# Repeated spectra in two row groups, the values' bias moved into the residual, wide head sums and new instruction orders in a fused attention and expert kernel

### What is the reference?

```python
def attention(query, key, value, ...):        # 16 heads of 8 features
    Q, K, V = query @ Wq + bq, key @ Wk + bk, value @ Wv + bv      # context cut to 56
    corr = irfft(rfft(Q) * conj(rfft(K)))     # along the tokens
    w, idx = top_k(corr.mean(over a head's features), 4)
    w = softmax(w)
    rolled = V shifted along the tokens by idx
    return (sum over k of w[k] * rolled[k]) @ Wo + bo

def experts(x, ...):                          # 8 experts, 512 hidden units
    logits = x @ Wr + br
    weights = softmax(logits where among the top 2, else -inf)
    h = gelu(x @ W1[e] + b1[e]);  out[e] = h @ W2[e] + b2[e]
    return sum over e of weights[e] * out[e]

x = x + tanh(g_xattn) * attention(layernorm(x), ctx, ctx, ...)
x = x + tanh(g_ffn) * experts(layernorm(x), ...)
```

### What does the change do?

- The repeated spectra of a half are made in one call: the tables of the two quarters have their ones in different rows (0 to 63 and 64 to 127), so each product now uses 64 rows only, and the two quarters' products alternate between two row groups of TensorE.
- The bias of the values is no longer a product that opens the values' bank. As the weights of a head sum to 1, bv @ Wo is added to the attention's output instead: one product makes it, VectorE adds it times the gate to the shared row, and GpSimd's residual waits for that.
- The head sums write 116 columns for three of four tiles instead of 16.
- The filler tile is 128 columns wide instead of 512 and is read as a broadcast column; there are 10 filler products instead of 11.
- The order of the lists of all engines changes, and some waits move from functions into the list.

```diff
-FILLERS = 11
+FILLERS = 10
-        filler = sb("filler", [D, 512], BF16)
+        filler = sb("filler", [D, D], BF16)
...
             def keep_busy(k, into):
                 for _ in range(k):
-                    pe.matmul(bank[:, into, :], filler[:, 0:D], filler[:, :], start=True, stop=True)
+                    pe.matmul(bank[:, into, :], filler[:, :], filler[:, 0:1].broadcast_to([D, 512]), start=True, stop=True)
             def values(half):
-                open_projection(2, half, HT)
-                pe.matmul(bank[:, half, 0:HS], wa_sb[:, 2, :], cf[:, half, :], start=False, stop=True,
-                          skip_group_check=True).then_inc(v_proj, 1)
+                pe.matmul(bank[:, half, 0:HS], wa_sb[:, 2, :], cf[:, half, :], start=True, stop=True).then_inc(v_proj, 1)
+            def bias_of_values():
+                pe.matmul(bank[0:PT, 7, QT * D:3 * D], tb[:, B_BV:B_BV + 1].broadcast_to([D, PT]), wa_sb[:, 3, :],
+                          start=True, stop=True).then_inc(bias_mm, 1)
             def head_sums(half, q):
...
-                    mm = pe.matmul(bank[0:PS, 4 + half, i * NH:(i + 1) * NH], qk[:, half, i * PS:(i + 1) * PS],
-                                   tb[:, B_SUM:B_SUM + NH], start=(i == 0), stop=(i == HT - 1), skip_group_check=True)
+                    width = NH if i == HT - 1 else PS
+                    mm = pe.matmul(bank[0:PS, 4 + half, i * D:i * D + width], qk[:, half, i * PS:(i + 1) * PS],
+                                   tb[:, B_SUM:B_SUM + width], start=(i == 0), stop=(i == HT - 1), skip_group_check=True)
-            def repeated(half, q):
-                if q == 0:
-                    pe.wait_ge(wown_ok, half + 1)
+            def repeated(half):
+                pe.wait_ge(wown_ok, half + 1)
                 for j in range(QT):
-                    mm = pe.matmul(bank[:, 2 + q, j * PS:(j + 1) * PS], tc[:, q * QT + j, :],
-                                   wown[:, half, :, :].rearrange("p n f -> p (n f)"), start=(j == 0), stop=(j == QT - 1),
-                                   skip_group_check=True)
-                mm.then_inc(wrep, 1)
+                    for q in range(2):
+                        rows = slice(64 * q, 64 * q + 64)
+                        mm = pe.matmul(bank[:, 2 + q, j * PS:(j + 1) * PS], tc[rows, q * QT + j, :],
+                                       wown[rows, half, :, :].rearrange("p n f -> p (n f)"), start=(j == 0), stop=(j == QT - 1),
+                                       skip_group_check=True, tile_position=(64 * q, 0))
+                        if j == QT - 1:
+                            mm.then_inc(wrep[q], 1)
# VectorE
+            def attention_bias():
+                ve.wait_ge(bias_mm, 1)
+                ve.wait_ge(pool, 1)
+                ve.scalar_tensor_tensor(out=shared[:, 0:D], in0=bank[0:PT, 7, QT * D:3 * D], scalar=tanh_g[0:PT, 0:1],
+                                        in1=shared[:, 0:D], op0=ALU.mult, op1=ALU.add).then_inc(bias_ok, 1)
...
             times_keys(1, 0)
+            scores(1, 0)
             inverted_a = inverse_sum(0, summed_a)
-            scores(1, 0)
+            attention_bias()
+            own_columns(0, inverted_a)
             times_keys(1, 1)
-            own_columns(0, inverted_a)
             scores(1, 1)
             weighted(0, 0)
             output_spectra(0, 0)
             weighted(0, 1)
+            output_spectra(0, 1)
             replaced(1)
-            output_spectra(0, 1)
# GpSimd
             gp.wait_ge(pool, 1)
+            gp.wait_ge(bias_ok, 1)
             residual(0, 0)
# ScalarE
             normalise(attended_tokens, 1, 2)
+            lead(1, 0)
+            lead(1, 1)
             gated(1, 0)
-            lead(1, 1)
             lead_of_tokens(0)
             gated(1, 1)
# TensorE
             keep_busy(FILLERS, 3)
+            context_spectra(0)
             pe.wait_ge(dc_ok, 1)
             pe.wait_ge(in_rows, 16)
-            open_projection(1, 4, HT)
-            context_spectra(0)
...
+            repeated(0)
             head_sums(1, 0)
-            pe.wait_ge(in_tc, 16)
-            repeated(0, 0)
             head_sums(1, 1)
-            repeated(0, 1)
+            pe.wait_ge(xres_ok, 2)
+            pe.wait_ge(v_ok, 2)
+            add_residual(0, 1)
+            output_products(0, 0)
+            correlations(1)
             add_residual(0, 0)
-            correlations(1)
-            output_products(0, 0)
```

More of the change, by code:

```diff
@@ L55 @@
 TAB_B = B_EVEN + 2
+B_BV = TAB_B
 P_B2, P_B1, P_WR = 0, E, E + E * HC
@@ L99, in build @@
         back = sb("back", [PT, 2, HT, D])
-        tb = sb("tb", [D, TAB_B])
+        tb = sb("tb", [D, TAB_B + 1])
         tc = sb("tc", [D, HT + 1, D])
         wa_sb = sb("wa_sb", [D, 4, D])
-        rows_sb = sb("rows_sb", [1, 3, D])
+        rows_sb = sb("rows_sb", [1, 2, D])
         shared = sb("shared", [PT, D + E])
@@ L191, in build @@
         wraw_ok, wt_mm, wt_ok = sem("shift_weights"), sem("shift_weights_transposed"), sem("shift_weights_t_in_sbuf")
-        ws_mm, wown_ok, wrep = sem("weight_spectra"), sem("weight_spectra_in_their_columns"), sem("weight_spectra_repeated")
+        ws_mm, wown_ok = sem("weight_spectra"), sem("weight_spectra_in_their_columns")
+        wrep = [sem("weight_spectra_repeated_0"), sem("weight_spectra_repeated_1")]
         of_mul, of_ok = sem("weights_times_values"), sem("output_spectra")
@@ L195, in build @@
         tanh_ok, xres_ok = sem("gates_ready"), sem("residual_with_bias")
+        bias_mm, bias_ok = sem("bias_of_values"), sem("attention_bias")
         xt_mm, xth_ok, xt_ok = sem("x2_transposed"), sem("x2_lead"), sem("x2_split")
@@ L206, in build @@
         sum_ok, stored = sem("sum_complete"), sem("stored")
-        XN_BY_VECTOR = ((0, 0), (0, 1), (0, 2), (0, 5), (0, 7), (1, 0), (1, 1), (1, 3), (1, 5), (1, 7), (1, 4))
-        XN_BY_SCALAR = ((0, 3), (0, 6), (0, 4), (1, 2), (1, 6))
-        LAST_TILES = {(0, 0, 0): ((xn_v, 2),), (0, 0, 1): ((xn_v, 3), (xn_s, 1)), (0, 1, 0): ((xn_v, 4), (xn_s, 3)), (0, 1, 1): ((xn_v, 5),), (1, 0, None): ((xn_v, 8), (xn_s, 4)), (1, 1, None): ((xn_v, 11), (xn_s, 5))}
+        XN_BY_VECTOR = ((0, 1), (0, 0), (0, 2), (0, 5), (0, 7), (1, 1), (1, 3), (1, 0), (1, 7), (1, 4), (1, 5))
+        XN_BY_SCALAR = ((0, 3), (0, 4), (0, 6), (1, 2), (1, 6))
+        LAST_TILES = {(0, 0, 0): ((xn_v, 2),), (0, 0, 1): ((xn_v, 3), (xn_s, 1)), (0, 1, 0): ((xn_v, 4), (xn_s, 2)), (0, 1, 1): ((xn_v, 5), (xn_s, 3)), (1, 0, None): ((xn_v, 8), (xn_s, 4)), (1, 1, None): ((xn_v, 11), (xn_s, 5))}
         HI_BY_VECTOR = ((0, 0), (2, 0), (1, 1), (3, 1))
@@ L374, in _ @@
             gp.wait_ge(lead_s, 2)
-            rest(0, 1)
+            rest(0, 1, 0)
+            rest(0, 1, 1)
+            rest(0, 1, 2)
+            invert(1, 0)
+            rest(0, 1, 3)
             gp.wait_ge(in_we[1], 16)
@@ L378, in _ @@
             rest(1, 0)
-            invert(1, 0)
             gp.wait_ge(lead_s, 4)
-            rest(1, 1)
+            rest(1, 1, 0)
+            rest(1, 1, 1)
+            rest(1, 1, 2)
+            invert(1, 1)
+            rest(1, 1, 3)
             gp.wait_ge(in_we[2], 16)
             lead(2, 0)
[L384 to L388, removed]
+            rest(2, 0)
             lead(2, 1)
@@ L463, in head_sums @@
                 act.wait_ge(heads, half + 1)
-                src = bank[0:PS, 4 + half, 0:HT * NH].rearrange("p (i h) -> p i h", h=NH)
+                src = tiled(bank[0:PS, 4 + half, 0:HT * D])[:, :, 0:NH]
                 for n in range(2):
@@ L515, in _ @@
             take(kf, 0, 4)
-            x_spectra(0, 0)
-            x_spectra(0, 1)
             take_swapped(kf, 0, 4, 1)
             take_negated(kf, 0, 4, 1, k_ok)
+            x_spectra(0, 0)
             context_spectra(1)
-            normalise(tokens, 0, 6)
+            x_spectra(0, 1)
             normalise(tokens, 0, 4)
-            lead(0, 0)
             act.wait_ge(in_g, 16)
             act.activation(tanh_g[:, :], g_sb[:, :], ACT.Tanh).then_inc(tanh_ok, 1)
+            lead(0, 0)
+            normalise(tokens, 0, 6)
+            x_spectra(1, 0)
+            x_spectra(1, 1)
             act.wait_ge(k_proj, 2)
             take(kf, 1, 5)
+            exponentials(0)
             take_swapped(kf, 1, 5, 1)
+            take_negated(kf, 1, 5, 1, k_ok)
             lead(0, 1)
[L530 to L533, removed]
+            weights_turned(0)
             act.wait_ge(v_proj, 1)
             take(vf, 0, 0)
-            lead(1, 0)
-            weights_turned(0)
             take_swapped(vf, 0, 0, 0)
+            take_negated(vf, 0, 0, 0, v_ok)
             act.wait_ge(v_proj, 2)
             take(vf, 1, 1)
-            take_negated(vf, 0, 0, 0, v_ok)
             take_swapped(vf, 1, 1, 0)
@@ L547, in _ @@
             gated(0, 1)
+            weights_turned(1)
+            attended(0, 0)
             act.wait_ge(wrc_mm, 1)
             act.copy(wrc[:, :], bank[:, 4, 0:E]).then_inc(wrc_ok, 1)
```

(95 more changed lines are left out.)

### What did one profiled run look like?

The page is one execution under the profiler, slowest core; times in us unless marked ns, Lnnn a source line. Parts: engine busy times, 40 slices in busy tenths (PEclk is TensorE's granted clock), DMA queues, the critical chain, the costliest instruction groups (busy, mean ns, idle before and its releaser), DMA issues.

```text
span 115.9 us, 1756 instructions
## 1 busy us (share of the span) xinstructions
PE 109.9 (95%) x578; PEld 93.7 (81%) x578; DVE 84.2 (73%) x174; ACT 81.6 (70%) x120; POOL 72.8 (63%) x74
## 2 busy tenths in 40 slices
PE   5999999999899999999999999999999999999960
PEld 2488677658578988999899999999999999999950
DVE  1473667869679998685986398787688836878891
ACT  0437986359479668977888868888778887788900
POOL 1113488813888603999999999999999422405500
PEclk9999999999999999999999999999999999999999
DMA  3999400130050050198095000300400030000004
GB/s 77 261 275 404 175 0 6 38 146 0 0 181 3 6 181 0 26 314 325 4 332 152 20 0 22 136 0 3 158 0 6 37 121 0 0 0 0 3 0 158
DMA packets 4223, 10.34 MB, mean 89 GB/s; under 512 B 837, under 2 KB 1590, under 8 KB 4214
## 3 DMA queue, kind: packets, MB, share of 16 engines
q1 hardware_dynamic: 3442, 9.65, 24.5%
q10 hardware_dynamic: 772, 0.59, 2.0%
HBM read 9.75 MB, written 0.49 MB: 88 GB/s over the span
## 4 chain that ended last, share of the span: by engine, by line
PE 88%; ACT 4%; DVE 3%; POOL 2%; issue 1%; DVEq 0%; POOLq 0%
PE bank L1072 34%; PE bank L1096 33%; PE bank L918 4%; PE bank L943 2%; PE bank L922 2%; PE bank L934 2%; PE bank L960 2%; POOL wel L343 2%; PE bank L955 2%; PE bank L949 2%; PE bank L968 1%; DVE kf L793 1%; PE bank L1006 1%; ACT L553 1%; PE bank L996 1%
## 5 line engine op out<-in xcount | busy, mean ns | idle before, releaser
L735 DVE TENSOR_TENSOR hidl<-prod,hidh 128x896 fp32r<-128x896 f32 (+1 forms) x37 | 46.8, 1270 | 15.1 <-ACT hidh L506 14.8
L499 ACT ACTIVATE prod<-bank,col_sb 128x896 f32<-128x896 f32 (+1 forms) x37 | 33.6, 909 | 14.2 <-PE bank L1072 12.2
L506 ACT CAST hidh<-prod 128x896 fp32r<-128x896 f32 (+1 forms) x33 | 28.9, 874 | 1.0
L397 POOL TENSOR_TENSOR cf<-cf,kf 128x448 f32<-128x448 f32 x12 | 19.6, 1644 | 11.7 <-DVE kf L793 11.6
L1072 PE MATMUL bank<-xth,weh 128*128 128x448 f32 x64 | 19.2, 369 | 0.5 <-POOL wel L343 0.4
L1096 PE MATMUL bank<-hidh,weh 128*128 128x448 f32 x64 | 19.4, 370 | 0.0
L1096 PE MATMUL bank<-hidl,weh 128*128 128x448 f32 x64 | 19.2, 367 | 0.0
L1096 PE MATMUL bank<-hidh,wel 128*128 128x448 f32 x64 | 19.2, 365 | 0.0
L1072 PE MATMUL bank<-xth,wel 128*128 128x448 f32 x64 | 19.0, 366 | 0.0
L1072 PE MATMUL bank<-xtl,weh 128*128 128x448 f32 x64 | 19.0, 366 | 0.0
L358 POOL CAST weh<-we_sb 128x512 fp32r<-128x512 f32 x12 | 13.3, 1109 | 5.8 <-issue 5.6
(11 more groups left out here) (120 smaller groups left out, 118.4 us busy)
## 6 DMA issues: line engine op xcount, KB each, us to landing
we_sb<-in_w_experts SPq DMA_DIRECT2D x8, 512.0 KB, 3.4
route_b<-route_scratch SPq DMA_DIRECT2D x8, 448.0 KB, 3.7
out<-vf SPq DMA_DIRECT2D x2, 224.0 KB, 1.9
tc<-in_tab_c SPq DMA_DIRECT2D x1, 320.0 KB, 6.4
tb<-in_tab_b SPq DMA_DIRECT2D x1, 230.0 KB, 5.9
back<-in_second SPq DMA_DIRECT2D x1, 224.0 KB, 5.5
front<-in_first SPq DMA_DIRECT2D x1, 137.4 KB
front<-in_first ACTq DMA_DIRECT2D x1, 137.4 KB
```

The lines of the kernel that those rows point to most:

```text
L397: gp.tensor_tensor(acc[:, half, :], acc[:, half, :], scaled[:, half, :], ALU.add).then_inc(acc_ok, 1)
L499: act.activation(hid[:, n % 2, places(halves), :], bank[:, banks_of(n, halves), 0:TOK], ACT.Gelu, bias=col_sb[:, P_B1 + n:P_B1 + n + 1]).t ...
L506: act.copy(hidh[:, n % SLOTS, places(halves), :], hid[:, n % 2, places(halves), :]).then_inc(hid_hi_s, 1)
L735: ve.tensor_tensor(hidl[:, n % SLOTS, places(halves), :], hid[:, n % 2, places(halves), :], hidh[:, n % SLOTS, places(halves), :].bitcast( ...
```

### How fast was the old version?

| | |
|---|---|
| two timed runs, us | 117.96 and 119.47 (median 118.72) |
| the profiled execution, us | 117.67, span 115.9 |
| TensorE busy (matmul) | 109.9 us, 95% of the span |
| VectorE, ScalarE, GpSimd busy | 84.2, 81.6, 72.8 us |
| granted TensorE clock | 1.00 of full speed |

### What did the forecast say?

TensorE was taken to bound almost everything. About -0.8 us before the second half's weights, -0.2 in the last stretch and -0.3 for orders and clearing made about -1.3, giving 117.3 us, range 116.0 to 118.6.

### Faster or slower?

Slower: a run takes 0.99% more time than it did.

The changed kernel took 119.94 us (median of 27 runs, 118.78 to 120.83) beside 118.95 us for the kernel before (26 runs). The ratio is 1.0099, 95% interval 1.0067 to 1.013: slower by 1.0 us by the medians and 1.2 by the ratio, where 117.3 us was forecast. All ratios leave out the executions in the slower of a kernel's two states, so they can differ a little from the quotient of the medians. The profiled execution took 119.05 us with a span of 117.3, beside 117.67 and 115.9 before.

A forecast was written before the change was run, and what follows sets the result against it.

The forecast's parts named there:

- what is won at the first expert product reaches the end: Expert loop: no TensorE gaps behind 31.57 us, matmuls unchanged, so any win must bring the first expert product forward.
- all new orders: Lists of the engines: with the filler's smaller clearing, -0.3 us, which the prediction said it couldn't price.
- The sum of the attention stage: Up to the first expert product: about -0.8 us before the second half's weights, -0.2 last stretch, -0.3 orders and clearing; about -1.3.
- one filler less: TensorE's fillers: one of eleven in 4.19 us goes, 0.38 us won.
- From those repeats to the first expert product: Last stretch: product hangs on ScalarE's third copy of x2; a cast goes ahead of the gate but fills a wait; -0.2 us.
- the repeats in two row groups: Repeated spectra on TensorE: 1.15 us per half about halved if the row groups run beside each other, 0.5 us won per half.
- The wide head sums: Head sums on TensorE: eight passes of 0.89 us become nearer to 1.15, 0.2 us more per half.
- The bias product: TensorE, attention stage: one added product of two passes, 0.29 us more.
- The bias on VectorE and the late residual: Strongest way to slower: residual waits for bias ahead of weight columns; with other losses about 2 us, ending at 120 us.

The follow-up runs named there:

- the one with the routing back: Changed kernel with logits and choice of experts on VectorE and tanh on ScalarE put back in their old places: 117.71 us, ratio 0.9971 to the kernel before.
- the two kernels before with moved calls: Kernel before with logits, tanh and choice moved as the change does: 120.64 us, ratio 1.0244; with only the choice moved: 121.82 us, ratio 1.0226.

### Why was the prediction wrong?

The forecast was 117.3 us, faster by about 1 per cent; the kernel became slower by 1 per cent.

**Main cause.** The change moved the choice of the two experts per token (seven small VectorE instructions) ahead of the split of a hidden chunk that TensorE needs next. In the changed kernel they took 2.31 us there (39.48 to 41.79). TensorE stood still for 0.97 us, and the three products behind the gap, of which one waited again for the remainder of the same chunk, took 0.35 us more. With that one call put back, all else as changed, these 1.3 us went, and the kernel took 117.80 us, a ratio of 0.9961 (0.9917 to 1.0006) where the change as it was has 1.0099 (1.0067 to 1.013). With that one call moved in the kernel before, it took 121.82 us, a ratio of 1.0226 (1.0149 to 1.0302); there VectorE also had to wait 0.91 us for its input, so that run overstates the price.

**The step that failed: what is won at the first expert product reaches the end.** The prediction said that TensorE was without gaps behind the first expert product, that the change left those matmuls alone, and that only what the attention stage loses could move the end. The matmuls were left alone, the lists that feed them were not. VectorE was busy for 12.76 of the 14.43 us in which TensorE had almost no gap, and with the choice moved its split came too late. The first expert product came 0.95 us earlier, but the stretch from there to TensorE's turning (transposing) of the routes, the weights of the chosen experts, took 15.54 us instead of 13.76. The prediction counted all new orders, together with the smaller clearing of the filler, as 0.3 us won that it could not price, and did not look at who waits for each moved call.

**The sum of the attention stage was of the right size, in part by luck.** It was 1.3 us (from the median of 118.72 that gives 117.4 us, not 117.3). The first expert product started at 31.57 us before and at 30.62 after. Over all profiles with the old attention stage (31.57, 32.41, 32.56, mean 32.18) and with the new one (30.62, 31.12, 31.03, 30.50, mean 30.82) the difference is 1.36. Single profiles of the same lists differ by up to 1 us, most of it at the start: the first product on loaded data started at 5.31, 5.99 and 5.99 us with the old lists, where the same eleven fillers took 4.19, 4.88 and 4.87 us, and at 4.88 to 5.23 with the new.

By the means of these profiles, 0.64 us of the 1.36 were won up to the first product on data (one filler less and the smaller clearing), and 0.92 from there to the repeats of the second half. From those repeats to the first expert product, where 0.2 us was counted as won, 0.2 was lost: 6.35 us in all three profiles with the old lists, 6.54 or 6.55 in all four with the new, although the repeats themselves became shorter. Which of the new orders costs that was not tried.

Of the other terms: the repeats in two row groups were taken at half of 1.15 us and took 0.71. The wide head sums were priced at 0.2 us more per half; those of one half took 0.89 us as before, since eight passes of 16 columns already took as long as eight of 116. The bias product took 0.47 us, not 0.29.

The repeats agree with a statement of the Trainium skill, "TensorEngine Tiling (Array Packing)", Key Properties: different tiles can load weights and multiply in parallel. In the trace the eight weight loads of the repeats start one by one every 0.11 us before and in pairs every 0.11 us after; the whole took 0.71 us for 1.15, short of half.

**The bias on VectorE and the late residual, named as the way to slower, were not it.** With the choice back, they were all still there, and the kernel was not slower. GpSimd's residual did start late, at 17.15 us behind the bias (16.68 to 17.01 on VectorE) instead of 13.84, and GpSimd's split of the weights ended at 41.46 us instead of 39.69. So it ran beside the choice, which made the loss larger: with the last pieces of that split held back, the choice took 1.56 us and the gap in front of the next product 0.20 us. That kernel still took 119.29 us, a ratio of 1.0042 (0.9999 to 1.0085).

**The gain of 0.95 us does not all come through even with the choice back.** The stretch from the first expert product to the turning of the routes takes 14.19 us there and 13.76 before. Of the 0.43, about 0.2 is a wait of TensorE for normalised tokens in the new order; the rest is one remainder that comes 0.17 us too late (the product that reads it starts at 39.44 us instead of 39.27), with a slower start behind it. What is left, a ratio of 0.996 to 0.997, isn't clear of no difference.

**A second gap.** In the four kernels with the choice early, TensorE also waits 0.3 to 0.7 us at 57 to 61 us, for the bank of the first expert that VectorE empties behind a remainder; that remainder took 1.91 to 2.19 us there and 1.09 to 1.42 in the three kernels with the choice late, which have no gap over 0.1 us there. So the second gap goes with the early place of the choice. GpSimd starts its next split when the routes are ready, at 45.29 us before and 45.18 in the changed kernel, while the hidden chunks there come 0.8 us later, so the two engines meet elsewhere. That this is the reason was argued from the times and not tried.

### What carries over to other kernels?

An engine that feeds a saturated one and is itself busy for most of the time (here 88 per cent) has little slack: for each call that moves in its list, find what stands behind it and who waits for that, and price the wait with the length of the moved call. Work that nobody needs soon (here the routes, due 4 us later) goes behind what the busiest engine needs next, not ahead of it. A gain early in a kernel is a gain only if each feeding list still comes in time afterwards, so the gaps of the busiest engine are to be looked at stretch by stretch to the end.

### What was not expected of the hardware?

**Some of VectorE's small instructions doubled beside GpSimd.** The two products of the choice took 0.48 and 0.50 us while GpSimd's split ran and 0.23 and 0.23 when it didn't, the addition of one, which has a single SBUF input, 0.42 and 0.20; the sum over eight experts took 0.22 and the reciprocal 0.55 in both. The Trainium skill, "SBUF — State Buffer", Who interferes with whom, says that a VectorE instruction with two SBUF inputs contends with a GpSimd instruction that reads SBUF, and that a reduction never does. For the two products and the sum the trace agrees; one comparison with two SBUF inputs took 0.16 in either case.

**TensorE's products come at two spacings at one granted clock.** Six products of 448 columns take 1.24 us in some stretches and 1.22 in others; two pieces of the chain of the kernel after (start, length, what):

```profile
55.72 1.24 PE bank L1107 x6
...
76.97 1.22 PE bank L1083 x6
```

The granted clock is 1.00 (2.4 GHz) in both stretches. Behind the turning of the routes the spacing changed once, at 57 to 61 us, in six of seven profiles: to the shorter one in the kernel before, the changed one and the one with the routing back, to the longer in the two kernels before with moved calls and in the one with GpSimd's split later; with only the choice back it was short throughout. Ahead of the turning both spacings occur; in the kernel before it was the shorter one from 36 to 45 us. Over the 50 us behind the change the longer one costs about 0.9 us (50 / 1.22 * 0.02 = 0.8, and 1.0 by the starts of the products). With the second gap that accounts for most of the 72.1 to 72.3 us that the three kernels with the longer spacing took from the turning of the routes to the end, where the other four took 70.4 to 71.1. What sets the spacing stays open.
